# Four stages of a graph network in one block, the last stage's first tiles beside the decoder's last ones

## What was changed

All four stages are issued in one block, so each engine goes on to the next stage's instructions by itself, and waits on semaphores stand where the meeting stood. The two copies of x are issued by SyncE's queue in thirds, after each of the first three pairs' stores. The first five masks of every later pair are made in the slots of the `more` loop. The decoder's banks for even tiles and odd tiles are exchanged, and the last stage's first two tiles (staging and products) are issued between the decoder's last steps. The buffers are placed anew so that both can stand side by side.

```diff
 # graph_block
+    def visit_place(p, i):
+        n = GROUP * STATIC * p + i
+        if p > 0 and i < GROUP:
+            return more_src, more_keys, i, n - GROUP + 1
+        in_ring = [m for m in range(n + 1) if m < GROUP * STATIC or m % (GROUP * STATIC) >= GROUP]
+        r = len(in_ring) - 1
+        return hot_src, hot_keys, r % RING, in_ring[r - RING] + 1 if r >= RING else 0
...
             for t in (2 * p, 2 * p + 1):
                 sp.dma_start(io["at_dram"][t, :, :, :], raw(s.at_[:, :, t * NT:(t + 1) * NT])).then_inc(at_stored[p % 2], 16)
+            own = slice(p * CH, min((p + 1) * CH, N + 128 - NT))
+            for to in ("x_bd", "x_ob") if p < NCH else ():
+                sp.dma_start(io[to][own, :], io["x"][own, :]).then_inc(s.x_copied, 16)
...
+            if p > 0:
+                dve.wait_ge(hot_free, GROUP * STATIC * p + GROUP)
             last_trip = dve.value_load(trips_i[0:1, p:p + 1], min_val=p + 2, max_val=(C - STATIC) * (p + 1) + 1)
 # encoder_block
-        for to in ("x_bd", "x_ob"):
-            act.dma_start(io[to], io["x"]).then_inc(x_copied, 16)
...
-        pe.wait_ge(w_ready, UNIT_W2 + 1)
+        pe.wait_ge(*s.w2_split)
+        pe.wait_ge(*s.counts_read)
         for j in range(ZC):
             m, cols = chunk(j)
+            if m == 0:
+                pe.wait_ge(s.z1_filled, min(PAIRS, -(-cols.stop // (2 * NT))))
 # decoder_block
+    y_banks = [banks[2:4], banks[0:2]]
...
-        for t in range(T):
+        for t in range(T - 1):
             if t >= 2:
-                fill(t - 2)
+                fill(act, t - 2)
...
-        for t in range(T - 2, T):
-            turn(t)
 # sage_block, scalar
+        for u in range(2):
+            stage(0, 0, u)
+        s.deviations(act, T - 1, 0)
+        s.roots(act, T - 1)
+        s.normalize(act, T - 2)
+        s.deviations(act, T - 1, 1)
+        s.roots(act, T)
+        s.fill(act, T - 2)
+        stage(0, 1, 0)
+        tile(0, 0, 0)
+        s.normalize(act, T - 1)
+        stage(0, 1, 1)
+        s.fill(act, T - 1)
+        tile(0, 0, 1)
 # sage_block, vector
+        for u in range(2):
+            stage(0, 0, u)
+        s.last_rows(dve)
+        for u in range(2):
+            stage(0, 1, u)
+            tile(0, 0, u)
 # sage_block, tensor
+        pe.wait_ge(s.y_read, 2 * (T - 1))
+        for u in range(2):
+            tile(0, 0, u)
+            s.turn_x2(pe, T - 2 + u)
 # program
-    for stage in (graph_block, encoder_block, decoder_block, sage_block):
-        with nc.Block() as block:
+    with nc.Block() as block:
+        for stage in (graph_block, encoder_block, decoder_block, sage_block):
             stage(nc, block, nc.alloc_semaphore, io, s)
```

More of the change, by code:

```diff
@@ L221, in _ @@
                 sp.dma_start(io["at_dram"][t, :, :, :], raw(s.at_[:, :, t * NT:(t + 1) * NT])).then_inc(at_stored[p % 2], 16)
+            own = slice(p * CH, min((p + 1) * CH, N + 128 - NT))
+            for to in ("x_bd", "x_ob") if p < NCH else ():
+                sp.dma_start(io[to][own, :], io["x"][own, :]).then_inc(s.x_copied, 16)
+        s.rows_normed, s.turns_read = (xhat_ready, 2 * PAIRS), (xhat_read, 2 * PAIRS)
+        s.counts_read, s.dense_read = (counts_out, 2 * GROUP * PAIRS), (z1_relu, KH * PAIRS)
+        s.z1_filled, s.wide_padded, s.w2_split = z1_split, (padded, 3), (w_ready, KD // 2 + 1)
         s.at_landed = [(at_stored[u], 32 * ((PAIRS + 1 - u) // 2)) for u in range(2)]
@@ L384, in visit @@
         def visit(n, g, v):
[L386 to L390, removed]
+            place_src, place_keys, slot, freed = visit_place(n // (GROUP * STATIC), n % (GROUP * STATIC))
+            if freed:
+                dve.wait_ge(hot_free, freed)
+            dve.tensor_scalar(place_src[0:EC, slot, 0:NT], iota[0:EC, 0:NT], tab[0:EC, 1, g, v:v + 1], None, ALU.is_equal)
+            dve.tensor_scalar(place_keys[0:EC, slot, :], iota[0:EC, :], tab[0:EC, 0, g, v:v + 1], None, ALU.is_equal)\
                .then_inc(hot_ready, 1)
@@ L557, in count @@
         def count(n, j, start, stop):
-            slot = n % RING
+            place_src, place_keys, slot, _ = visit_place(n // (GROUP * STATIC), n % (GROUP * STATIC))
             pe.wait_ge(hot_ready, n + 1)
-            mm = pe.matmul(ps_counts[j][:, 0:KEYS], hot_src[0:EC, slot, :], hot_keys[0:EC, slot, :],
+            mm = pe.matmul(ps_counts[j][:, 0:KEYS], place_src[0:EC, slot, :], place_keys[0:EC, slot, :],
                            start=start, stop=stop)
@@ L667, in encoder_block @@
     t_mm, t_out, h_added, h_hi, h_ready = sem("t_mm"), sem("t_out"), sem("h_added"), sem("h_hi"), sem("h_ready")
-    x_copied, x_summed = sem("x_copied"), sem("x_summed")
+    x_summed = sem("x_summed")
     at = Map(nc, s.stage_at)
@@ L689, in encoder_block @@
     assert at.at <= s.ring_at, at.at - s.ring_at
+    s.h_split, s.z1_products, s.z1_split = (h_ready, T * LAYERS), (z_mm, KB * NCH * (LAYERS + 1) + KH * NCH), z_split
+    s.z1_relued = (z_out, KB * NCH * (LAYERS + 1) + KH * NCH)
+    s.wd_split, s.z1_chunks = wd_ready, 2 + KB * NCH * (LAYERS + 1)
+    s.rows_turned, s.sums_free = (t_out, KB * T * LAYERS), (b_norm, T * LAYERS)
     ps_z, ps_g, ps_t = s.banks[0:2], s.banks[2:6], s.banks[6:8]
@@ L796, in _ @@
             halves(n, SLOT[n])
-        pool.wait_ge(x_copied, 32)
+        pool.wait_ge(s.x_copied, 16 * 2 * NCH)
         for t in range(T):
@@ L1127, in _ @@
         w2 = s.wring[:, 0, :, :].rearrange("p h (k m) -> p h k m", k=KH)
-        pe.wait_ge(w_ready, UNIT_W2 + 1)
+        pe.wait_ge(*s.w2_split)
+        pe.wait_ge(*s.counts_read)
         for j in range(ZC):
             m, cols = chunk(j)
+            if m == 0:
+                pe.wait_ge(s.z1_filled, min(PAIRS, -(-cols.stop // (2 * NT))))
+            if cols.stop > N:
+                pe.wait_ge(*s.wide_padded)
             if j >= 2:
@@ L1169, in decoder_block @@
     wn_in, wn_hi, wn_ready = [sem("wn_in0"), sem("wn_in1")], sem("wn_hi"), sem("wn_ready")
-    at = Map(nc, s.dec_at)
-    w_f32 = [at(f"wn_f32_{u}", [128, 512], F32) for u in range(2)]
+    at = Map(nc, s.dec_small_at)
+    w_f32 = s.wn_f32
     squares = at("squares", [128, D], BF16)
@@ L1181, in decoder_block @@
         for n in ("square_sum", "var_eps", "root", "rstd", "scratch")]
[L1182 to L1186, removed]
+    assert at.at <= s.dec_small_at + 3456, at.at - s.dec_small_at
+    xo, y, z = s.xo, s.xy, s.dec_z
     gain_row = s.gain_row
     x2, banks, ht = s.rows, s.banks, s.ht
+    y_banks = [banks[2:4], banks[0:2]]
     @block.sync
@@ L1206, in store @@
             sp.dma_start(io["x2_dram"][t, :, :], x2[t % 2][:, :]).then_inc(x2_out[t % 2], 16)
+        sp.wait_ge(*s.h_split)
         for t in range(2, T):
@@ L1221, in _ @@
     def _(pool):
+        pool.wait_ge(*s.z1_products)
         pool.memset(eps[:, :], EPS).then_inc(const_set, 1)
@@ L1239, in _, with deviations, roots @@
                 pool.dma_start(w_f32[u][:, :], io["w_neigh"][0, 0, k + 2]).then_inc(wn_in[u], 16)
+    def deviations(act, t, j):
+        u, own = t % 2, (t + j) % 2
+        act.wait_ge(mean_ready[j], t + 1)
+        act.wait_ge(sq_ready[1 - j], t + j)
+        act.activation(squares[0:NT, :], (z if j else y)[u][0:NT, :], ACT.Square,
+                       bias=minus_mean[j][u][0:NT, :], accum_out=square_sum[own][0:NT, j:j + 1])\
+           .then_inc(sq_ready[j], 1)
+    def roots(act, t):
+        act.wait_ge(sq_ready[0], min(t + 1, T))
+        act.wait_ge(sq_ready[1], t)
+        act.activation(root[t % 2][0:NT, :], square_sum[t % 2][0:NT, :], ACT.Sqrt, bias=eps[0:NT, :],
+                       scale=1.0 / D).then_inc(root_ready, 1)
@@ new lines, in normalize, with fill @@
+    def normalize(act, t):
+        u = t % 2
+        act.wait_ge(shift_ready, t + 1)
+        act.wait_ge(x2_out[u], 16 * (t // 2) + 16)
+        act.wait_ge(x2_turned, t + 1)
+        act.activation(x2[u][0:NT, :], z[u][0:NT, :], ACT.Identity, bias=shift[u][0:NT, :],
+                       scale=rstd[(t + 1) % 2][0:NT, 1:2]).then_inc(x2_ready, 1)
+    def fill(act, t):
+        act.wait_ge(x2_turned, t + 3)
+        for b in range(2):
+            act.activation(ht[:, 4 * b:4 * b + 4, t * NT:(t + 1) * NT],
+                           banks[4 + 2 * (t % 2) + b][:, 0:4 * NT].rearrange("p (k n) -> p k n", k=4), ACT.Copy)\
+               .then_inc(ht_filled, 1)
@@ L1241, in _ @@
+    s.wn_split, s.x1_read = (wn_ready, KD), (z2_ready, T - 2)
+    s.deviations, s.roots, s.normalize, s.fill = deviations, roots, normalize, fill
+    s.ht_filled, s.x2_done, s.y_products, s.y_read = ht_filled, (x2_ready, T + 2), (y_mm, T), y_added
     @block.scalar
     def _(act):
[L1243 to L1273, removed]
         for u in range(2):
@@ L1278, in _ @@
         act.wait_ge(const_set, 4)
-        for t in range(T):
+        for t in range(T - 1):
             if t >= 2:
-                fill(t - 2)
-            deviations(t, 0)
-            roots(t)
+                fill(act, t - 2)
```

(127 more changed lines are left out.)

## What the kernel has to compute

```python
x = _layernorm(x + gnn_ref(x, edge_index, ...))      # encoder, 3 layers, decoder
x = _layernorm(x + sage_ref(x, src, dst, ...))       # two layers
# gnn_ref: 1250 nodes, 20000 edges, rows of 1024
h = relu(layernorm(x) @ W1 + b1) @ W2 + b2
for i in range(3):
    z = h + segment_sum(h[src], dst)
    h = h + relu(layernorm(relu(z @ Wa[i] + ba[i]) @ Wb[i] + bb[i]))
return layernorm(x + relu(h @ Wd1 + bd1) @ Wd2 + bd2)
# sage_ref: two layers, the first with relu
mean = segment_sum(h[src], dst) * deg_inv
h = h @ W_self + mean @ W_neigh + b
```

## Baseline

| what | value |
|---|---|
| time, median of 3 | 1141.66 us (1140.97 to 1142.63) |
| the profiled execution: time, span | 1139.84 us, 1138.0 us |
| TensorE busy, mean granted clock | 1026.1 us (90%), 0.942 |
| VectorE, ScalarE, GpSimd busy | 532.1, 351.0, 254.9 us |
| 24 products of one tile of the last stage, in the chain of waits | 5.55 to 5.60 us |
| first matmul of encoder, decoder, last stage | 181.12, 404.28, 484.66 us |

### Profiler output for the unedited kernel

The page is one execution under the profiler, slowest core; times in us unless marked ns, Lnnn a source line. Parts: engine busy times, 40 slices in busy tenths (PEclk is TensorE's granted clock), DMA queues, the critical chain, the costliest instruction groups (busy, mean ns, idle before and its releaser), DMA issues.

```text
span 1138.0 us, 14851 instructions
## 1 busy us (share of the span) xinstructions
PE 1026.1 (90%) x4862; PEld 824.3 (72%) x4862; DVE 532.1 (47%) x1314; ACT 351.0 (31%) x632; POOL 254.9 (22%) x314
## 2 busy tenths in 40 slices
PE   5799997298988589699999999999999999999996
PEld 2566667187988468577777777778888778777775
DVE  7988852137556658633222233221324332434455
ACT  5454532015243437722111122111342111222222
POOL 3000000184132433170600333300604200500000
PEclk9788888599999889889999999999999999999998
DMA  5144338689200248430422310432441433302534
GB/s 190 39 82 83 46 63 229 213 187 206 63 19 1 111 133 290 171 117 18 131 91 75 126 43 22 148 112 97 135 156 59 142 119 122 116 0 82 164 131 133
DMA packets 48232, 127.13 MB, mean 112 GB/s; under 512 B 17712, under 2 KB 18721, under 8 KB 47953
## 3 DMA queue, kind: packets, MB, share of 16 engines
q1 hardware_dynamic: 33622, 74.91, 22.5%
q0 software_dynamic: 8000, 27.02, 9.4%
q10 hardware_dynamic: 6554, 24.47, 6.3%
HBM read 101.76 MB, written 45.13 MB: 129 GB/s over the span
## 4 chain that ended last, share of the span: by engine, by line
PE 57%; DVE 0%; ACT 0%; issue 0%; DVEq 0%; ACTq 0%
PE bank L1632 39%; PE bank L1653 16%; PE bank L1379 1%; ACT h_rows L1558 0%; DVE f_st L85 0%; DVE h_stage L1580 0%; ACT h_stage L1532 0%; DVE o L1603 0%; DVE f_mv L88 0%; ACT f_rt L1555 0%; DVE f_rs L63 0%; DVE f_sh L95 0%; DVE f_rs L71 0%; DVE f_sc L65 0%; DVE f_sc L67 0%
## 5 line engine op out<-in xcount | busy, mean ns | idle before, releaser
L1580 DVE TENSOR_TENSOR h_stage<-h_turned,h_stage 128x1000 fp32r<-128x1000 f32 x80 | 106.0, 1326 | 382.0 <-ACT h_stage L1532 382.0
L1632 PE MATMUL bank<-w_neigh,h_stage 128*125 128x512 f32 x960 | 228.7, 399 | 4.2 <-DVE h_stage L1580 4.2
L1632 PE MATMUL bank<-w_self,h_stage 128*125 128x512 f32 x960 | 229.5, 394 | 0.0
L1632 PEld LDWEIGHTS bank<-w_neigh,h_stage 128*125 128x125 f32 x960 | 178.9, 187 | 50.0 <-DVE h_stage L1580 4.6
L1632 PEld LDWEIGHTS bank<-w_self,h_stage 128*125 128x125 f32 x960 | 177.9, 185 | 44.9
L1653 PE MATMUL bank<-g_rows,a_stage 125*125 125x512 f32 x800 | 192.2, 394 | 0.0
L1532 ACT ACTIVATE h_stage<-h_turned 128x1000 fp32r (+1 forms) x80 | 83.7, 1048 | 318.0 <-PE bank L1632 304.9
L1653 PEld LDWEIGHTS bank<-g_rows,a_stage 125*125 125x125 f32 x800 | 148.4, 186 | 37.4
L1056 PE MATMUL bank<-a_turned,gn 125*128 125x418 f32 x360 | 70.5, 354 | 2.9 <-DVE gn L918 2.9
L1494 POOL CAST w_self<-w_stage 128x512 fp32r<-128x512 f32 x32 | 20.2, 632 | 233.1 <-PE bank L1632 220.6
L1056 PEld LDWEIGHTS bank<-a_turned,gn 125*128 125x128 f32 x360 | 67.0, 188 | 4.4 <-DVE gn L918 3.6
(11 more groups left out here) (200 smaller groups left out, 1117.6 us busy)
## 6 DMA issues: line engine op xcount, KB each, us to landing
a_stage<-at_dram SPq DMA_DIRECT2D x40, 625.0 KB, 4.1
w_stage<-w_self POOLq DMA_DIRECT2D x32, 256.0 KB, 3.2
at_dram<-a_turned SPq DMA_DIRECT2D x10, 625.0 KB, 9.6
w_stage<-w_neigh POOLq DMA_DIRECT2D x24, 256.0 KB, 3.0
dec_y<-x_bd SPq DMA_DIRECT2D x10, 512.0 KB, 4.1
dec_x<-x_ob SPq DMA_DIRECT2D x10, 512.0 KB, 4.7
x_dram<-h_rows SPq DMA_DIRECT2D x10, 512.0 KB, 3.2
h_dram<-o ACTq DMA_DIRECT2D x20, 256.0 KB
```

What stands on the lines that cost most here:

```text
L1580: dve.tensor_tensor(st[u][:, 1, :, :], ht[:, :, bass.ds(t * NT, NT)], raw(st[u][:, 0, :, :]), ALU.subtract).then_inc(st_ready, 1)
L1632: mm = pe.matmul(out, st[u][:, a, k, :], w[:, b, k * 512:(k + 1) * 512], start=(k == 0 and p == 0), stop=(k == KD - 1 and p == 2))
```

## Timing with the edit

Faster: a run takes 2.9% less time than it did.

The kernel takes 1109.14 us (median of 4; 1108.6 to 1109.41), beside 1142.14 us for the kernel before in the same session: a ratio of 0.9712, 95% interval 0.9695 to 0.9729, or 33 us faster. 1096 us was forecast, with a range that began at 1085 and ended at 1107; the kernel is 2 us above it.

A forecast was written before the change was run, and what follows sets the result against it. TensorE was taken to bound the kernel, idling at three seams and in the graph loop. Gains of 26 + 3 + 11 + 5 = 45 us were to turn 1141.66 into about 1096 us, 8 times in 10 between 1085 and 1107.

The forecast's parts named there:

- first seam: Between graph loop and encoder layers: weights land before they are needed, W2 product starts earlier; 26 us gained.
- graph loop: Stage over pairs of row tiles: five more masks made ahead in four pairs gain about 5 us; copies cost no engine time.
- degree step: After the W2 product, before the layers' first products: a step of some 4 us, forecast to stay.
- second seam: Between layers and decoder: the 2.1 us wait at the decoder's first product and some slow clock go; 3 us gained.
- Third seam: Between decoder and last stage: the last stage's first two tiles start among the decoder's last steps; 11 us gained.
- The strongest way to the other side: Slower, chance 0.03: copies stall the graph loop by some 37 us, interleaved tail gives nothing; about 1148 us.

## Afterwards

### Why the prediction was wrong

**What decided the time.** The kernel went from 1142.14 to 1109.14 us, 33 us, and most of it comes from the first seam, between the graph loop (which goes over five pairs of row tiles) and the encoder's layers. There the layers' first weights are no longer behind the copies of x. Before, the copies (10 MB) filled the DMA engines just when those weights were asked for, and TensorE idled 20.48 us; now the products with them begin 30.52 us after the last pair's W1 products instead of 57.47, which is 26.95 us less. With only the copies moved, in the old kernel, that stretch was 40.71 us; the rest of the seam's gain is the meeting of engines that went, the W2 product that it slowed, and 2.85 us at the degree step. The start of the last stage gave 11.90 us and the second seam with the decoder 2.2. Against this stand 9.96 us lost in the graph loop, because the copies, now issued in thirds by SyncE's queue inside the loop, stand in front of that loop's row loads. Issuing the same rows ahead of the same copies, on the same queue, took the kernel from 1109.14 to 1096.86 us.

**First seam, forecast 26 us: right.** The forecast said that the load of the weights would be over before it is needed, that the W2 product would start 4.27 us earlier, and that a degree step of some 4 us would stay. 26.95 us were measured, with these reasons: no idle time before the W2 product, the split of the weights begun ten us early and ended at 199.07, six us early, and a degree step of 4.1 us. The W2 product ran in 13.87 us. Before, the granted clock showed 0.50 in the 4 us in which that product began, after 4.27 us without work, which is the level of 1.2 GHz; after, it was 1.00 throughout.

**Second seam, before the decoder, forecast 3 us: short.** The wait of 2.1 us that was to go is gone, but the stretch of the layers with this wait gave 1.47 us, so the layers themselves took some 0.6 us more; what cost that is not shown. The decoder gave 0.75 us.

**Third seam, the last stage's start, forecast 11 us: right.** 11.90 us. The first tile was to start 4.3 us after the last turn and started 4.39 us after it; the delayed normalizations of the last two tiles were hidden behind products, as forecast: TensorE waited 0.3 us for them.

**The graph loop, forecast 5 us gained: wrong, 9.96 us lost.** This is the step that failed: a swing of 15 us, where the whole sum was off by 14 (45 forecast, 30.9 between the two spans). Two things were said there.

The larger error is the price of the copies, put at nothing: "the copies cost no engine time there, only DMA time between row loads". They cost 13.1 us, as the old kernel with the copies alone moved shows. The DMA engines do have time for them, but only after the rows: between 70 and 82 us of the kernel before the DMA share was 0.01 or less, while the rows were issued right behind a pair's stores. With the copies between stores and rows, the rows landed 20.38 us after issue, instead of 7.4 us at the median before. VectorE stood 7.04 us for the rows at the second pair, ScalarE stood behind VectorE, and TensorE idled 5.46 us behind ScalarE, after which its product ran on at the granted clock of 0.50. With the rows issued first, and the masks made as before, the loop from its first to its last W1 product took 117.39 us beside 117.36 in the kernel before: there the sentence on the copies comes true.

The smaller error is the 5 us for making five more masks of a pair ahead, in slots lent by the loop for further masks. With these slots taken out again, rows going first in both, the kernel was 3.6 us slower, and the last pair began 3.09 us later. 13.1 us lost and 3.1 gained make the 10.0 measured.

**The strongest way to the other side** was named rightly, the copies stalling the row loads, but priced at 37 us and a lost last-stage gain. (Its 1148 us does not come exactly out of its own terms: 1141.66 - 26 - 3 + 37 is 1149.7.) It came about in part, 13 us of it: only two of the three thirds have row loads behind them, a third is done in 12.7 us (the median landing of its second copy in the run with rows first), and the loop waits only for what the rows are late beyond their slack. Put into the sum in place of nothing, 13.1 us give about 1109.8 us. That this is so near to 1109.14 is in part luck, as the small errors of the other terms nearly cancel.

**Was it the order of issue, or just the copies' share of the DMA engines?** The order in time. With the rows first the copies' bytes are the same and the loop loses nothing. With the copies on ScalarE's hardware queue instead, issued at about the same point, the kernel took 1103.43 us; rows landed in 13.8 us and stores in 19.3 us. A queue of their own for the copies won back 5.7 of the 12.3 us that going first won.

### What to carry to other kernels

Before a large transfer is moved to "a stage where the DMA engines have time", look at what the same stage asks for next, and issue that first: here the order of issue was worth 12.3 us, beside the 33 us of the whole change. Another queue was only half a protection against bulk copies. A wait that stays the same in total can hide a gain (TensorE's wait for masks was 14.0 us without and 13.8 with the lent slots, which were worth 3.6 us), so compare the time from one stage's mark to the next.

### What the runs showed of the hardware

A DMA queue of one engine's own did not keep small loads from waiting for bulk copies on another. In the kernel before, SyncE's three small loads and one weight load landed 33.6 and 34.4 us after issue, while ScalarE's queue moved the two copies; in the kernel after, with no copies beside them, such loads took 3.1 and 3.6 us at the median. The profile of the kernel before between 178 and 222 us (queues: packets, MB, share; issues: KB, us to landing):

```profile
q10 hardware_dynamic: 256, 10.26, 69.2%
q1 hardware_dynamic: 596, 0.97, 8.1%
...
x_bd<-x ACTq DMA_DIRECT2D x1, 5012.0 KB, 20.1
x_ob<-x ACTq DMA_DIRECT2D x1, 5012.0 KB, 35.4
w_f<-w_units SPq DMA_DIRECT2D x1, 512.0 KB, 34.4
bb_row<-bb SPq DMA_DIRECT2D x3, 128.0 KB, 33.6
```

10.26 MB in 256 packets is 40 KB a packet, and 0.97 MB in 596 packets is 1.6 KB. The Trainium skill (DMA: Bandwidth & Descriptors, Queues, rings and completion order) has each engine change between queues packet by packet. This trace agrees with it, since the loads landed only as the copies ended: over 16 engines it is 16 packets of the copies and 37 of the loads for each, so by an estimate from these counts, one packet of each in turn lets the copies end first.

Not expected either is what an issue costs. SyncE's two issues of thirds took 1.79 and 1.38 us right behind the stores, but 0.62 and 0.59 us when they were issued about 10 us later; with the copies on ScalarE's queue, the issue of two stores grew from 1.51 to 7.63 us.

VectorE was slowed by GpSimd: with the copies alone moved, a cast and a subtraction of 128x418 elements took 1.24 and 2.61 us beside GpSimd's split of the weights, and 0.38 and 0.59 us just before it; in the kernel after, such a cast beside the split took 2.33 us.
